# Another order of steps on VectorE, ScalarE and TensorE in a graph layer with neighbour pooling

## The diff under test

On VectorE the parts `picks`, `extract` and `fold` are taken apart and interleaved: the search of the words stands among the folds of the chunks, the mask of the second picks is made in the middle of the step and that of the first picks for the next step's tile near the end. `pick` becomes two tensors with a semaphore each, and a new semaphore (`y_read`) tells that `ps_y` was read. On TensorE the output product and the words come first; the transposes are split in two halves that stand among the pick chunks, and the four ranks follow each other. ScalarE makes its four codes in a row and normalises at the end. The work for the list moves from the end of VectorE's step to its middle. The diff, cut:

```diff
-        pick = sb("pick", [P, L, KB, P], F32R)
+        pick = [sb(f"pick{q}", [P, KB, P], F32R) for q in range(L)]
...
-        pick_done = sem("pick_done")
+        pick_done = sems("pick_done", L)
+        y_read = sem("y_read")
...
-            def picks(three):
+            def second_picks(three):
                 done(dve, chunk_free[NCH - 1], three.t, 1)
-                for q in range(L):
-                    last = dve.tensor_scalar(pick[:, q, :, :], code[:, three.p % 2, :, :], float(q), None, ALU.is_equal)
-                    if q < L - 1:
-                        then(last)
-                last.then_inc(pick_done, 1)
-                fresh()
...
+                done(dve, code_done[NQ - 1], three.t)
+                dve.tensor_scalar(pick[1][:], code[:, three.p % 2, :, :], 1.0, None,
+                                  ALU.is_equal).then_inc(pick_done[1], 1)
+
+            def first_picks(two):
+                done(dve, chunk_free[1], two.t, 1)
+                done(dve, code_done[NQ - 1], two.t)
+                dve.tensor_scalar(pick[0][:], code[:, two.p % 2, :, :], 0.0, None, ALU.is_equal).then_inc(pick_done[0], 1)
+
+            def top_words(two, h):
+                u = two.p % U
+                free(dve.tensor_reduce(n_rest[:, h, u:u + 1], ps_words[h][:, :, WORDS], AX_X, ALU.add))
+                return free(dve.max(out=most[:, 8 * h:8 * h + 8], in_=ps_words[h][:, :, 0:WORDS]))
+
+            def arrived(three, j):
+                dve.wait_ge(rows_in[three.p % 2][j],
+                            16 * len(ROWS_OF[j]) * (three.t // 2 + 1 if isinstance(three.t, int) else twos(three) + 1))
+
+            def meet(three, c):
+
+                k = len(ROWS_OF[c])
+                done(dve, chunk_done[c], three.t)
+                arrived(three, c)
+                return free(dve.tensor_tensor(chunks[c][:, 0:k, :], chunks[c][:, 0:k, :],
+                                              rows[:, three.p % 2, ROWS_OF[c].start:ROWS_OF[c].stop, :], ALU.max))
+
+            def first_chunk(three):
+                far = rows[:, three.p % 2, 0:4, :]
+                arrived(three, 0)
+
+            def next_chunk(three, c, met):
+                far = rows[:, three.p % 2, 0:4, :]
+                done(dve, chunk_free[c - 1], three.t)
+                dve.tensor_tensor(far, chunks[c][:], far, ALU.max).then_inc(chunk_free[c], 1)
+
+            def halve(three):
+                far = rows[:, three.p % 2, 0:4, :]
+                near = free(dve.tensor_tensor(far[:, 0:2, :], chunks[3][:, 0:2, :], far[:, 0:2, :], ALU.max))
+                return near, free(dve.tensor_tensor(chunks[3][:, 2:4, :], chunks[3][:, 2:4, :], far[:, 2:4, :], ALU.max))
+
+            def finish(three, halved):
+                far, r = rows[:, three.p % 2, 0:4, :], three.p % (2 * U)
+                after(halved[1])
...
                 done(dve, res_done, nine.t, 2)
-                return free(dve.scalar_tensor_tensor(out=z[:, b, :], in0=ps_y[:], scalar=0.0, in1=x_sb[:, nine.p % U, :],
-                                                     op0=ALU.max, op1=ALU.add))
+                dve.scalar_tensor_tensor(out=z[:, b, :], in0=ps_y[:], scalar=0.0, in1=x_sb[:, nine.p % U, :],
+                                         op0=ALU.max, op1=ALU.add).then_inc(y_read, 1)
+
+            def statistics(nine):
+                done(dve, y_read, nine.t)
+                return free(dve.bn_stats(out=stats[:], in_=z[:, nine.p % 2, :]))
 
...
+            def step(g, p, half):
+                one, two, three, six, seven, nine, ten = (lagged(g, p, half, k) for k in (1, 2, 3, 6, 7, 9, 10))
+                of = listed(g, p, half, 24)
+                if of:
+                    list_residual(of)
+                if six and six.p % U == 0:
+                    flags(six)
+                if two:
+                    done(dve, words_sum, two.t)
+                    top_words(two, 0)
+                if three:
+                    first_chunk(three)
+                if two:
+                    both = top_words(two, 1)
+                if three:
+                    second_picks(three)
+                if two:
+                    after(both)
+                    dve.sem_inc(words_read, 1)
+                    first = free(dve.max(out=most_in[:, 0:8], in_=most[:]))
+                if three:
+                    met = meet(three, 1)
+                if two:
+                    after(first)
+                    replaced = free(dve.match_replace(out=most_left[:], in_to_replace=most_in[:, 0:8], in_values=most[:],
+                                                      imm_value=0.0))
+                if ten:
+                    inverted = scale_of(ten)
+                if three:
+                    next_chunk(three, 1, met)
+                if two:
+                    after(replaced)
+                    second = free(dve.max(out=most_in[:, 8:16], in_=most_left[:]))
+                if ten:
+                    after(inverted)
+                    shift_of(ten)
+                if two:
+                    u = two.p % U
+                    after(second)
+                    free(dve.tensor_scalar(absent[:], most_in[:, 0:G], 0.0, None, ALU.is_equal, ALU.add,
+                                           accum_out=n_absent[:, u:u + 1]))
+                    then(dve.tensor_scalar(most_in[:, 0:G], most_in[:, 0:G], float(N), node_end[:, bass.ds(two.g, 1)],
+                                           ALU.min, ALU.subtract))
+                    dve.scalar_tensor_tensor(out=idx[:, two.p % 2, :], in0=absent[:], scalar=FOUND, in1=most_in[:, 0:G],
+                                             op0=ALU.mult, op1=ALU.subtract).then_inc(idx_ready, 1)
+                list_work(g, p, half)
+                if three:
+                    met = meet(three, 2)
+                if nine:
+                    residual(nine)
+                if three:
+                    next_chunk(three, 2, met)
+                if nine:
+                    counted = statistics(nine)
+                if two:
+                    first_picks(two)
+                if one:
+                    rests(one)
+                if nine:
+                    after(counted)
+                    moments(nine)
+                if three:
+                    finish(three, halve(three))
+                if six and six.p % U == 0:
+                    spots(six)
+                if seven and seven.p % U == 0:
+                    list_add(seven)
+                after(n)
+                fresh()
+                if seven and seven.p % U == 0:
+                    review(seven)
...
-                    done(act, pick_done, one.t, 2)
+                    done(act, pick_done[1], one.t, 2)
...
-                now, one, three, eight, nine, ten = (lagged(g, p, half, k) for k in (0, 1, 3, 8, 9, 10))
-                split = three and three.p % 2 == 0 and not (isinstance(three.g, int) and three.g == B - 1)
+                now, one, two, three, eight, nine, ten = (lagged(g, p, half, k) for k in (0, 1, 2, 3, 8, 9, 10))
                 if one:
                     masks(one)
                 if now:
                     signs(now)
-                if split:
+                if one:
+                    for q in range(NQ):
+                        codes(one, q)
+                if three and three.p % 2 == 0 and not (isinstance(three.g, int) and three.g == B - 1):
                     part(three)
-                if nine:
-                    deviation(nine)
-                if one:
-                    codes(one, 0)
-                    codes(one, 1)
-                if ten:
-                    normalise(ten)
-                if one:
-                    codes(one, 2)
-                    codes(one, 3)
                 if eight:
                     columns(eight)
                 of = listed(g, p, half, 22)
...
+                if ten:
+                    normalise(ten)
+                if nine:
+                    deviation(nine)
...
-            def flip(one):
+            def flip(one, h):
 
                 done(pe, sign_done, one.t)
-                for h in range(2):
-                    done(pe, code_done[2 + h], one.t, 1)
-                    if h == 0:
-                        done(pe, hT_done, one.t, 8)
-                    else:
-                        done(pe, words_read, one.t, 1)
-                    for k in range(8):
-                        c = 8 * h + k
-                        last = pe.transpose(ps_mask[h][:, k, :], sign_sb[:, c * P:(c + 1) * P], ident_h[:])
-                    last.then_inc(mask_t[h], 1)
+                done(pe, code_done[2 + h], one.t, 1)
+                if h == 0:
+                    done(pe, hT_done, one.t, 8)
+                else:
+                    done(pe, words_read, one.t, 1)
+                for k in range(8):
+                    c = 8 * h + k
+                    last = pe.transpose(ps_mask[h][:, k, :], sign_sb[:, c * P:(c + 1) * P], ident_h[:])
```

(83 more changed lines are left out.)

## The computation

```python
mask = A != 0
pri = -jnp.arange(N, dtype=jnp.float32)
scores = jnp.where(mask, pri, neg_inf)
vals, idx = jax.lax.top_k(scores, S)          # S = 25
valid = vals > neg_inf
feats = jax.vmap(lambda x, i: x[i])(X, idx)
feats = jnp.where(valid[..., None], feats, neg_inf)
agg = feats.max(axis=2)
degree = mask.sum(axis=-1)
agg = jnp.where((degree <= S)[..., None], jnp.maximum(agg, 0.0), agg)
h = jnp.concatenate([X, agg], axis=-1)
out = jax.nn.relu(jnp.einsum('bnf,fo->bno', h, W) + b)
...
x = _layernorm(x + _L0_gnn_ref(adj, x, L0_gnn_W, L0_gnn_b), axis=-1)
```

## Baseline

| What | Value |
|---|---|
| median of three runs | 3268.69 us |
| profiled execution, its own time | 3271.77 us |
| its span | 3270.2 us |
| PE busy | 2116.9 us (65%) |
| VectorE (DVE) busy | 2230.7 us (68%) |
| ScalarE (ACT) busy | 1336.3 us (41%) |
| GpSimd (POOL) busy | 1734.6 us (53%) |
| mean share of TensorE's clock granted | 0.779 |

### One profiled run, no edit

How to read it: one execution, slowest core, us unless ns; L and a number is a source line. 1 busy time by engine, 2 the same in 40 slices (tenths; PEclk the granted TensorE clock), 3 DMA queues, 4 the chain that set the end, 5 groups by cost and what they waited for, 6 DMA issues and landing times.

```text
span 3270.2 us, 46540 instructions
## 1 busy us (share of the span) xinstructions
PE 2116.9 (65%) x16105; PEld 1925.5 (59%) x16232; DVE 2230.7 (68%) x4602; ACT 1336.3 (41%) x1618; POOL 1734.6 (53%) x1594
## 2 busy tenths in 40 slices
PE   5676766677666676567665676666666667666672
PEld 4666755566555665556655665556665656555561
DVE  5667676666777667776677666677666776666675
ACT  4444444344343443444433444344443444334421
POOL 6545545465455564555645565455644555445553
PEclk9878877787777787777877787778777778777786
DMA  4222232233232332323223332223232233222321
GB/s 140 96 95 76 91 106 89 92 105 105 74 109 91 99 103 70 105 91 109 93 70 109 98 105 84 90 87 112 92 97 83 89 107 111 79 85 68 104 65 55
DMA packets 146590, 304.85 MB, mean 93 GB/s; under 512 B 41519, under 2 KB 99684, under 8 KB 129015
## 3 DMA queue, kind: packets, MB, share of 16 engines
q1 hardware_dynamic: 73264, 185.23, 16.5%
q0 software_dynamic: 72960, 115.52, 12.0%
HBM read 371.85 MB, written 17.83 MB: 119 GB/s over the span
## 4 chain that ended last, share of the span: by engine, by line
PE 43%; DVE 39%; issue 16%; DVEq 1%; POOL 1%; ACT 0%; DMA 0%; POOLq 0%
PE ps_pick L1013 20%; PE ps_y L1039 12%; DVE pick L535 5%; DVE most L547 5%; PE ps_work L962 4%; DVE rows L599 3%; DVE ps_pick L588 3%; DVE rows L602 3%; DVE ps_pick L603 2%; DVE list_top L711 2%; DVE ps_pick L596 2%; PE ps_work L976 2%; DVE list_adj L718 2%; DVE ps_pick L605 2%; DVE rest L530 1%
## 5 line engine op out<-in xcount | busy, mean ns | idle before, releaser
L388 POOL DMA_INDIRECT rows<-in_x_dram,idx x1280 | 1375.7, 1075 | 1033.9 <-DVE idx L566 668.0
L1013 PE MATMUL ps_pick<-xp,pick 128*128 128x256 f32 x8192 | 1132.4, 291 | 7.8 <-DVE pick L535 6.7
L1013 PEld LDWEIGHTS ps_pick<-xp,pick 128*128 128x128 f32 x8192 | 1037.0, 194 | 24.7 <-DVE pick L535 7.5
L962 PE MATMUL ps_work<-ident_h,sign_sb 128*128 128x128 bf16 x2048 | 236.0, 286 | 812.9 <-DVEq L549 797.0
L962 PEld LDWEIGHTS ps_work<-ident_h,sign_sb 128*128 128x128 bf16 x2048 | 187.4, 130 | 837.1 <-issue 837.1
L851 ACT COPY mask<-ps_work 128x1024 bf16<-128x1024 bf16 x256 | 257.8, 1008 | 658.9 <-PE ps_work L962 658.9
L868 ACT ACTIVATE rows<-zeros 128x2560 f32<-128x2560 f32 x128 | 298.9, 2336 | 521.3 <-DVE agg L607 521.3
L1039 PE MATMUL ps_y<-w_sb,hT 128*128 128x256 f32 x1024 | 421.9, 585 | 0.0
L861 ACT ACTIVATE code<-ps_work,code_bias 128x512 bf16<-128x512 f32 x512 | 328.1, 684 | 186.3 <-PE ps_work L976 185.5
L535 DVE TENSOR_SCALAR pick<-code 128x2048 fp32r<-128x2048 bf16 x256 | 315.8, 1234 | 84.5 <-issue 72.3
L615 DVE SCALAR_TENSOR_TENSOR z<-ps_y,x_sb 128x256 f32<-128x256 f32 x128 | 54.4, 425 | 466.4 <-PE ps_y L1039 465.9
(11 more groups left out here) (134 smaller groups left out, 2725.7 us busy)
## 6 DMA issues: line engine op xcount, KB each, us to landing
adj_sb<-in_adj_dram SPq DMA_DIRECT2D x128, 1024.0 KB
rows<-in_x_dram,idx POOLq DMA_INDIRECT x1280, 2.5
x_sb<-in_x_dram SPq DMA_DIRECT2D x128, 128.0 KB, 5.3
out_dram<-res SPq DMA_DIRECT2D x128, 128.0 KB
x_piece<-in_x_dram SPq DMA_DIRECT2D x56, 256.0 KB, 5.1
list_rows<-in_x_dram,list_idx POOLq DMA_INDIRECT x200, 2.9
list_rows<-in_x_dram SPq DMA_DIRECT2D x1, 2048.0 KB, 8.2
w_sb<-in_L_gnn_W_dram SPq DMA_DIRECT2D x1, 512.0 KB, 8.9
```

Source lines behind the costliest of these rows:

```text
L388: pool.indirect_dma_start(out=rows[:, b, k, :], out_offset=None, in_=x_rows, in_offset=bass.IndirectOffsetOnAxis(ap=idx[:, b, k:k + 1], ax ...
L962: last = pe.transpose(ps_mask[h][:, k, :], sign_sb[:, c * P:(c + 1) * P], ident_h[:])
L1013: last = pe.matmul(ps_pick[c % 2][:, o, :], pick[:, q, k, :], xp[:, three.half, k, part, :], start=(k == blocks[0] and part == 0), stop=(k ...
```

## Timing with the edit

The kernel now needs 13.3% less time.

The changed kernel takes 2834.77 us (median of four runs, 2820.99 to 2846.04) against 3268.36 us (3266.69 to 3273.04): a ratio of 0.8669 with a 95% interval of 0.863 to 0.8709, 434 us less. The profiled execution has a span of 2844.4 us against 3270.2 us.

The account below looks back on a forecast made before the run. The prediction took a relay between VectorE and TensorE, neither full, to bound the kernel. Its terms summed as 3268.7 - 648 - 60 + 256 + 80 = 2897 us, given as 2900 us, range 2780 to 3040 us.

Parts of the forecast that it names:

- Both waits gone, 648 us: Inside VectorE's step, the waits for the output product (465.9 us) and the second pick chunk (182.1 us) disappear: 648 us saved.
- 2 us idle at the start of each step, 256 us given back: At VectorE's step start, words behind the output product leave about 2 us idle: 256 us lost.
- 60 us saved behind the reviews: TensorE's output and words fill part of VectorE's idle time after steps ending in a review: 2 us in each of 31.
- 80 us for smaller gaps: Second transposes waiting for both searches, ranks for mask copies, longer semaphore chains: 0.6 us a tile, 80 us lost.
- The strongest way to slower: Output ahead of words uncovered, interleaved searches delay pick chunks: 6.5 us paid per step for 5 saved, about 3450 us; slower: 0.06.

## Looking back

### Why the prediction was right about the gain, and where its terms were off

**The main cause.** TensorE works through its step in order. Before, the second half of a tile's transposes waited until VectorE had read the words (797.0 us in all, 6.2 us a tile), and the output product and the first two pick chunks stood behind that wait although they needed nothing from it. When the words had been read, TensorE made up for them while VectorE waited: 465.9 us for the product, 182.1 and 48.3 us for the two chunks. In the kernel before, TensorE's wait and VectorE's for the first chunk:

```profile
PE ps_work L962 <- DVEq L549: 797.0, 127, 11.8
```

```profile
DVE rows L585 <- PE ps_pick L1013: 48.3, 78, 3.2
```

The change puts the product and these chunks ahead of the wait. Three runs show it. With only the product moved to the head the old kernel took 3076.74 us; with only the first mask made early and the first chunk ahead of the transposes it took 2999.9 us; with both it took 2908.47 us, 363 of the 434 us gained. What is left, some 70 us, comes with the rest of the change, which sends the second chunk ahead too (VectorE waited 271.4 us for it with both moves), takes the search apart among the folds and reorders ScalarE and the work for the list; these were not tried one by one.

**The time.** 2900 us was forecast, within 2780 to 3040; it took 2834.77 us, 65 us less. The direction and the mechanism hold; three terms of the sum don't, and one is missing. That it came this near is in part luck: 162 us too much at the head of the step and 80 us on the wrong side of the sum stood against some 300 us of new waits, for gathered rows, that it put at nothing.

**Both waits gone, 648 us: right in substance.** The wait for the product and that for the second chunk disappeared. That for the first chunk grew from 48.3 to 94.4 us. VectorE's waits for TensorE fell by some 530 us, from 736 to 203 us (before: 465.9 + 182.1 + 48.3 + 19.4 + 12.2 + 5.7 + 2.0; after: 94.4 + 93.9 + 7.8 + 6.6).

**2 us idle at the start of each step, 256 us given back: too much.** VectorE was to stand there because the words come behind the product. Measured: 93.9 us of waiting for the words. The step that failed was to take the product at its old length. Before, it ran behind idle time, and TensorE's granted clock shows that; the columns are the stretch, its length, busy time with instructions, granted clock, DMA share and GB/s. First the kernel before (the idle stretch, the transposes, the product, and a pick chunk with its ranks), then the kernel after (the product):

```profile
1538.30:1543.70 5.40, 0.00 (x0) 0.77 0.05 14
1543.70:1544.80 1.10, 1.04 (x10) 0.50 0.05 9
1544.80:1548.40 3.60, 3.60 (x12) 0.54 0.24 73
1550.30:1552.80 2.50, 2.50 (x22) 1.00 0.98 386
```

```profile
1525.90:1528.00 2.10, 1.94 (x9) 1.00 0.55 169
```

The product itself in the two timelines, before and after:

```profile
1544.78 3.53 PE L1039 MATMUL ps_y<-w_sb,hT 128*128 128x256 f32 x8
```

```profile
1525.95 1.89 PE L1058 MATMUL ps_y<-w_sb,hT 128*128 128x256 f32 x8
```

Behind 5.4 us without work the clock is at 0.50 over the transposes and at 0.54 over the product, nearly all of it at the lower level of 1.2 GHz, and the product takes 3.53 us; behind the fourth pick chunk it is at 1.00, 2.4 GHz, and the product takes 1.89 us. The Trainium skill, "TensorE: Matmul & The Clock Gate", section "What's actually happening", names these two levels, the lower for an idle and the upper for a busy array; the trace agrees. Over the kernel the product went from 421.9 to 279.0 us; these 143 us are of the size of the 162 us by which the term was too large. The clock is not the main cause of the gain, though. With added products that kept TensorE busy in the old order the mean granted clock rose from 0.779 to 0.851 and the time fell by only 58 us; with only the product moved to the head the clock rose less, to 0.807, and the time fell by 196 us. How much of the 434 us is the clock's was not separated: the added products left 482.4 of the 797.0 us of idle time.

**60 us saved behind the reviews: not there.** VectorE's idle time behind its branches that nothing in the profile explains was 129 us before (72.3 + 56.9, ahead of two instructions) and 141 us after (115.6 + 25.8):

```profile
DVE pick L535 <- issue: 72.3, 17, 7.5
DVE list_adj L718 <- issue: 56.9, 14, 4.4
```

The pause of 7.5 us that was read behind one review is the longest of 31; the mean is 4.2 us. TensorE does run the product in that time, but VectorE's own pause did not become shorter.

**80 us for smaller gaps: of the wrong sign.** VectorE's busy time fell by 138 us with the same 4602 instructions, and its idle gaps of under 0.3 us, added up from its timeline, fell from 136 to 49 us. An instruction that must wait for the one before starts behind its end; one that need not starts while the other still finishes. Two pairs of 0.42 us, the first free of each other, the second not, in VectorE's timeline before:

```profile
1538.50 0.42 DVE L604 TENSOR_TENSOR rows<-ps_pick,rows 128x256 f32<-128x256 f32 x1
1538.84 0.42 DVE L605 TENSOR_TENSOR ps_pick<-ps_pick,rows 128x256 f32<-128x256 f32 x1
1539.30 0.42 DVE L607 TENSOR_TENSOR agg<-ps_pick,rows 128x256 f32<-128x256 f32 x1
```

The starts are 0.34 and 0.46 us apart: 0.12 us for a dependence. The search was a chain of such steps; among the folds each has an independent neighbour. With both moves but the search in one block VectorE was busy for 2186.4 us with 146 us of such gaps, after for 2092.9 us with 49 us. So the rest of the change took some 190 us off VectorE's own time, and the 271.4 us of waiting for the second chunk; no more than some 70 us of it came off the time, as new waits, for gathered rows above all, stood in their place. Which of the two gave the 70 us was not separated.

**A term that was missing: the gathered rows.** GpSimd's gathers, ten for each tile and mostly 1.3 us from issue to issue, become what VectorE waits for: 208.7 us ahead of the second and third fold and 50.1 us ahead of the first, with 41.2 us for the list's adjacency rows, none of it listed before. With three of the ten gathers left out the kernel took 2640.1 us, 195 us less, and the waits for rows fell from 259 to 47 us. So some 200 us of what the new order could have saved went into this wait.

The shorter step alone does not bring this wait: with only the two moves of TensorE's work and the early mask the kernel took 2908.47 us and has no such wait in its list, while the changed kernel with the product put back took longer, 2942.08 us, and has 276 us of it. In the old order, and with the two moves, the first fold stands behind the whole search of its step; in the new order it stands at the head of the step, ahead of most of the search. So less time is left from the numbers of the rows to gather (`idx`) to the first fold of the same tile, a step later. One tile before and one after:

```profile
1528.37 0.17 DVE L566 SCALAR_TENSOR_TENSOR idx<-absent,most_in 128x10 int32<-128x10 f32 x1
...
1550.65 1.22 DVE L585 TENSOR_TENSOR rows<-ps_pick,rows 128x1024 f32<-128x1024 f32 x1
```

```profile
1521.10 0.17 DVE L825 SCALAR_TENSOR_TENSOR idx<-absent,most_in 128x10 int32<-128x10 f32 x1
...
1532.09 1.22 DVE L566 TENSOR_TENSOR rows<-ps_pick,rows 128x1024 f32<-128x1024 f32 x1
```

Over the 128 tiles the median of this time is 25.1 us before, 21.6 us with the two moves and 13.0 us after, while the median step, 24.3 us before, is 21.1 and 19.4 us. Ten gathers at 1.3 us are 13 us. The first two for the tile shown after:

```profile
1522.19 1.00 POOL L390 DMA_INDIRECT rows<-in_x_dram,idx  x1 [8.88 <-DVE idx L825]
1523.49 1.00 POOL L390 DMA_INDIRECT rows<-in_x_dram,idx  x1 [0.30 <-issue]
```

**The strongest way to slower**, a head of the step that delays the words with nothing to cover it, at about 3450 us, did not come. The place at the head costs 93.9 us of waiting for words, and putting the product back behind the second transposes made the changed kernel 107 us slower (2942.08 us): TensorE then stood for 530.0 us ahead of the words, where the change has 433 us at the head of the step (191.2 us ahead of the product, 241.5 us ahead of the words).

### What to carry to other kernels

On an engine that works in order, look for the longest wait in the middle of its step and ask of all that stands behind it whether it needs what is waited for; what doesn't goes ahead, into idle time, and the engine that consumes it reads it late. Parts that shorten the same relay don't add up (196 and 273 us alone, 363 together), so try them together before judging one. And reckon with the engine that was off the path before: an order that needs its result earlier in the step leaves it less time, here 13 us in place of 25 for GpSimd's gathers, which took back some 200 us.

### What the runs showed of the hardware that was not expected

The same eight products took 3.53 us behind 5.5 us of idle TensorE and eight transposes, at a granted clock of 0.54, and 1.89 us behind a pick chunk, at 1.00, so a wait costs again in the work behind it. The clock's cost also moves: with only the product moved to the head of the step, the first pick chunk stood behind the idle time and the transposes, and over the stretch with it the granted clock was 0.61.

A wait of a VectorE instruction for the one just before it cost 0.12 us at 256 columns. The Trainium skill, "VectorE: DVE Perf Modes", section "The DRAIN you can't avoid", says of a chain of eight copies that a semaphore behind each cost nothing extra. Here, with other instructions, the starts are 0.34 us apart without a wait and 0.46 us with one, and the measurement decides for this kernel.
